# One attention-and-experts kernel: its beginning and self-attention in another order, and the experts' second product cut in two

## The chip, the cores and the metric

The kernel runs on one core of a Trainium2 chip. The number that counts is device time in microseconds (us) of one launch. The core has a matrix engine (TensorE, PE in the rows; its weight loads are PEld), a vector engine (VectorE, DVE), a scalar engine (ScalarE, ACT), GpSimd (POOL), and SyncE (SP), which here issues nearly all transfers (DMA). Each engine works through its own list of instructions in order; they meet only at semaphores, so a wait at the head of a list holds all that is behind it.

## The reference

```python
# x (8, 256, 256); ctx (8, 77, 256): two gated layers
x = x + tanh(g_xattn[0]) * L0_xattn(layernorm(x), ctx, ctx)   # 16 heads of 16
x = x + tanh(g_ffn[0])   * L0_ffn(layernorm(x))               # self-attention, then experts
x = x + tanh(g_xattn[1]) * L1_xattn(layernorm(x), ctx, ctx)
x = x + tanh(g_ffn[1])   * L1_ffn(layernorm(x))

# L0_ffn: heads of 8 in self-attention; the router picks 2 of 8 experts per token
mla = softmax(Q @ K.T / sqrt(8)) @ V  ->  @ o_w + o_b
w, i = top_k(softmax(mla @ router_w + router_b), 2)
moe  = sum over the 2 of  w * (gelu(mla @ w1[i] + b1[i]) @ w2[i] + b2[i])
return hs + 0.3 * moe
```

## The kernel before

The program has three stages with barriers between: attention (the cross attention of layer 0 and the self-attention of its feed-forward part), the experts, and layer 1. The change touches the first two.

*Attention.* There are 16 items: i = 0 to 7 are the batches in cross attention, i = 8 to 15 the same batches in self-attention. Each item passes through steps with short names. On the way in: `stats`, `rstd`, `xn` normalise x; `xT` transposes it (PE), `xTh` and `xTl` split it in a high and a low part (ACT, DVE), `qk` makes q and k, `qe` evicts them (ACT), `qd` is SP's sends that spread q over partitions. `first` and `max` are score products for the row maximum (L629), `firste` and `maxe` their reductions on DVE (L378), `mT`, `mTe` and `nd` transpose the maxima and send them into an extra row of q. Then `sc` are the score products for the softmax (L616), `ex` the exponentials (ACT), `pv` the products with V (L656), `ave` their eviction. On the way out: `at` transposes (L673), `te` divides by the sums (L385, L388), `aoT`, `o`, `oe` are the output projection, `moT`, `lg`, `lge` the router's logits. `w`, `wh` and `wl` load one expert weight and split it in a high and a low part (SP, ACT L502, DVE L327).

The items are software-pipelined. In iteration i the step `s` works on item i + AHEAD[s] (3 for stats, 2 for xT and first, 1 for max, 0 for sc, -1 for te), and the order of steps on each engine within an iteration is written out by hand in the strings of ORDER; `pipeline` walks them. A step's number is its part: an item of self-attention has sc0 to sc7, and first0, first1, max2 to max7. A product `sc r` uses two of the array's four groups of 32 rows, `max m` the other two when the numbers fit, so that an sc and the max that stands next to it can run side by side.

Ahead of the pipeline stand straight blocks of code, one for each engine, that transpose and split the context, split the weights of k, v and q, and make K and V of the context for all batches. Only behind them does `pipeline` begin, at iteration -3.

*Experts.* The tokens' two choices are sorted into 39 tiles of 128 rows. For each tile n PE does h (first product), y of tile n-1 (second product: four pieces of the inner dimension, three products each), t (the transposes of h of tile n) and x (the transposes of the inputs of tile n+2). ACT evicts h, and applies Gelu behind t; DVE evicts y of n-1 and then splits Gelu's result into e_gTh and e_gTl, two halves, for y of tile n.

Of the kernel before, what the change touches and what calls it, by code (L numbers as in the profile page):

```python
# [32 lines left out]
    3: "stats rstd xn", 2: "xT xTh xTl qk qe qd v ve first firste", 1: "max maxe mT mTe nd", 0: "sc ex pv ave w",  # L33
    -1: "at te aoT aoTh o oe rows moT moTh lg lge wh wl", -2: "gap gae gat gai"}.items() for w in words.split()}
# [5 lines left out]
def orders(pe, dve, act):  # L40
# [7 lines left out]
LAST_CROSS_ORDER = {  # L48
# [10 lines left out]
SELF_ORDER = orders(  # L59
# [3 lines left out]
END_ORDER = {0: orders("at aoT o moT lg", "gap0 te gat0 oe gai0", "gae0 aoTh moTh lge"), 1: orders("", "gap1 gat1 gai1", "gae1")}  # L63
ORDER = {i: CROSS_ORDER for i in range(-3, B - 2)}
# [46 lines left out]
def program(nc, t, out):  # L111
    ctx = ExitStack()
    with ctx:
# [81 lines left out]
        def attention():  # L195
# [5 lines left out]
            def tb(name, shape, dt=F32):  # L201
# [29 lines left out]
                "ca cb kone kd zero moe0 moe1 mh gap gae".split() + list(SELF.counts)  # L231
# [73 lines left out]
            for name in ("wk", "wv", "wq"):  # L305
# [23 lines left out]
            def dve_steps(dve):  # L329
# [84 lines left out]

                def per_expert(a):
                    return a.unsqueeze(2).to_broadcast([P, a.shape[1], E])
# [38 lines left out]
                return {"stats": stats_, "xn": xn_, "xTl": xTl, "ve": ve, "maxe": maxe, "firste": maxe, "te": te, "oe": oe, "wl": wl, "gap": gap, "gat": gat,  # L455
                        "gai": gai}

            def act_steps(act):
# [6 lines left out]
                def qe(f):  # L465
                    after(act, "pp", upto("pp", f + 1))
                    after(act, "qd", upto("qd", f))
                    for u in range(2):
                        ins = act.activation(qk[:, u, :], qk_ps[:, u, :], ACT.Identity, bias=bqk[kind_of(f).tag][:, u:u + 1])
# [33 lines left out]

                def gae(_, n):
# [14 lines left out]
                return {"xTh": xTh, "qe": qe, "mTe": mTe, "ex": ex, "ave": ave, "aoTh": aoTh, "moTh": moTh, "lge": lge, "wh": wh, "gae": gae}  # L519
# [55 lines left out]
            def pe_steps(pe):  # L575
# [13 lines left out]
                def qk_(f):  # L589
                    after(pe, "xTl", upto("xTl", f + 1))  # L590
                    for u in range(2):
# [1434 lines left out]
```

## Time and profile before

| | |
|---|---|
| median of 3 runs | 1211.2 us (1211.0 to 1216.9) |
| the profiled execution | 1211.81 us, its span 1210.0 us |
| PE busy | 965.3 us (80%) |
| DVE, ACT, POOL busy | 652.0 us (54%), 397.3 us (33%), 219.7 us (18%) |
| up to 68.33 us (first sc) | PE busy 36.04 us |
| 68.33 to 210.00 us, cross attention | PE busy 127.97 of 141.67 us |
| 281.26 to 450.10 us, most of self-attention | PE busy 146.68 of 168.84 us, mean granted clock 0.84 |
| 531.00 to 692.00 us, experts' tiles | PE busy 135.98 of 161.00 us, clock 0.97 |

A busy PE is not a PE at full speed: the granted clock is 1.00 (2.4 GHz) or 0.50 (1.2 GHz) at any one time. In a timeline row the columns are start and duration in us, engine, line, operation, the tile written, the tiles read, the shape, and in brackets how long the engine had been idle before it and what ended that. "issue" there means that no semaphore of the profile explains the wait. SPq rows are SP issuing a transfer. Rows of products that overlap start before the one ahead has ended.

### The profile page before, as it was taken

The page shows a single profiled execution, that of the slowest core. Times are in us where ns is not written, and L with a number is a line of the kernel's source. Part 1 is how long each engine was busy: PE and PEld are TensorE (multiplying, and loading weights), DVE is VectorE, ACT ScalarE, POOL GpSimd, SP SyncE. Part 2 cuts the span into 40 slices and gives each one's busy share as a digit, 9 for nine tenths or more (in the row PEclk, how much of TensorE's full clock was granted, in tenths as well). Part 3 has the DMA queues.
Part 4 walks back from the last instruction along what each step waited for, and adds up shares of the span by engine and source line. Part 5 has one row for each costly group of instructions (what it writes and reads, how often), then busy time and mean ns, then how long its engine had stood idle before and what let it go on. Part 6 is the DMA issues. An engine that isn't in the chain of part 4 may idle for free. (4 is left out here: it accounts for less than half of the span.)

```text
span 1210.0 us, 18647 instructions
## 1 busy us (share of the span) xinstructions
PE 965.3 (80%) x6296; PEld 703.7 (58%) x6296; DVE 652.0 (54%) x1529; ACT 397.3 (33%) x706; POOL 219.7 (18%) x261
## 2 busy tenths in 40 slices
PE   4688898898888887289999456889898889889773
PEld 3566676565555554168778223657575666657551
DVE  2323545555555431745555236667777767777643
ACT  2023443244444433144554111222223233322221
POOL 3031000000000000132221024141514243341200
PEclk9667989789888877589999777899999999999885
DMA  6200111001111100322221530000000001000000
GB/s 188 64 23 28 55 31 53 11 28 37 37 37 37 37 10 9 121 64 67 70 67 54 195 132 20 0 21 1 21 3 17 3 17 37 22 22 5 9 5 9
DMA packets 40107, 50.50 MB, mean 42 GB/s; under 512 B 6861, under 2 KB 32765, under 8 KB 39901
## 3 DMA queue, kind: packets, MB, share of 16 engines
q1 hardware_dynamic: 36621, 40.16, 10.1%
q0 software_dynamic: 3408, 9.31, 2.7%
q8 instruction: 47, 0.77, 0.3%
q14 instruction: 31, 0.25, 0.1%
HBM read 35.38 MB, written 9.31 MB: 37 GB/s over the span
## 5 line engine op out<-in xcount | busy, mean ns | idle before, releaser
L378 DVE TENSOR_REDUCE at_negmax<-ps 128x4 f32<-128x1024 f32 (+1 forms) x96 | 104.1, 1084 | 150.2 <-PE ps L629 149.5
L482 ACT ACTIVATE a_pt<-ps 128x1024 f32<-128x1024 f32 (+1 forms) x96 | 97.9, 1022 | 96.5 <-PE ps L616 96.2
L629 PE MATMUL ps<-at_k,at_q 32*128 32x256 f32 x512 | 87.2, 466 | 5.7 <-DVE at_negmax L378 5.7
L616 PE MATMUL ps<-at_q,at_k 32*128 32x256 f32 x512 | 87.5, 477 | 1.1 <-ACT a_pt L482 1.1
L524 POOL TENSOR_TENSOR rstd<-var,minus_half 128x2 f32<-128x2 f32 x16 | 11.2, 698 | 349.9 <-DVE var L337 349.9
L1081 PE MATMUL ps<-moe_w,e_gTh 128*128 x312 | 60.8, 293 | 11.6 <-DVE e_gTl L1164 11.5
L616 PEld LDWEIGHTS ps<-at_q,at_k 32*128 32x128 f32 x512 | 52.1, 224 | 28.1 <-issue 21.8
L1127 ACT ACTIVATE e_g<-ps,e_b 128x128 f32<-128x128 f32 x156 | 44.5, 368 | 70.3 <-PE ps L1072 70.3
L1081 PEld LDWEIGHTS ps<-moe_w,e_gTh 128*128 128x128 f32 x312 | 47.9, 188 | 28.1 <-issue 28.1
L1897 PE MATMUL ps<-c_xT,c_w 128*128 128x256 f32 x256 | 60.1, 396 | 3.6 <-DVE c_xT L1497 3.6
L1904 PE MATMUL ps<-c_w,c_hT 128*128 128x256 f32 x256 | 58.8, 384 | 3.9 <-ACT c_hT L1769 3.9
L1044 POOL DMA_INDIRECT e_xs<-mo_rows,e_ids x39 | 39.2, 1004 | 118.6 <-PE ps L1053 100.5
L629 PEld LDWEIGHTS ps<-at_k,at_q 32*128 32x128 f32 x512 | 51.5, 217 | 13.3 <-DVE at_negmax L378 10.4
L656 PE MATMUL ps<-a_pt,at_v 128*32 128x256 f32 x512 | 42.7, 460 | 19.9 <-issue 17.6
L1880 PE MATMUL ps<-c_gm,c_qT 128*128 128x256 f32 x256 | 58.5, 388 | 0.0
L1897 PEld LDWEIGHTS ps<-c_xT,c_w 128*128 128x128 f32 x256 | 50.9, 199 | 11.7 <-DVE c_xT L1497 4.3
L1447 POOL TENSOR_TENSOR c_qrn<-c_qss,minus_half 128x8 f32<-128x8 f32 x32 | 53.0, 1670 | 23.9 <-DVE c_qss L1589 23.7
L490 ACT ACTIVATE a_av<-ps 128x256 f32<-128x256 f32 (+1 forms) x48 | 21.8, 454 | 101.1 <-PE ps L656 101.0
L1904 PEld LDWEIGHTS ps<-c_w,c_hT 128*128 128x128 f32 x256 | 47.5, 190 | 11.5 <-ACT c_hT L1769 5.7
L1063 PE MATMUL ps<-moe_w,e_xTh 128*128 x156 | 53.2, 423 | 0.7 <-DVE e_xTl L1152 0.7
L1880 PEld LDWEIGHTS ps<-c_gm,c_qT 128*128 128x128 f32 x256 | 49.4, 196 | 6.7
L629 PEld LDWEIGHTS ps<-a_kk,at_q 32*128 32x128 f32 x512 | 42.1, 234 | 19.0 <-DMA at_q<-at_zeros 14.7
(302 smaller groups left out, 2110.0 us busy)
## 6 DMA issues: line engine op xcount, KB each, us to landing
moe_raw<-in_moe_w SPq DMA_DIRECT2D x16, 512.0 KB, 3.9
y_slots<-e_ys SPq DMA_DIRECT2D x39, 128.0 KB, 1.7
at_q<-at_qk SPq DMA_DIRECT2D x32, 64.0 KB
mo_rows<-a_tmp SPq DMA_DIRECT2D x8, 256.0 KB, 2.1
c_w<-in_l_w SPq DMA_DIRECT2D x2, 1024.0 KB, 12.3
out<-x SPq DMA_DIRECT2D x16, 128.0 KB, 1.7
x<-in_x SPq DMA_DIRECT2D x1, 1536.0 KB, 7.7
a_pt<-in_a_wk SPq DMA_DIRECT2D x4, 256.0 KB, 5.0
```

The lines of the kernel that those rows point to most:

```text
L378: dve.tensor_reduce(dst, src, X, ALU.max, negate=True).then_inc(s["maxe"], 1)
L482: act.activation(pt[0:k.NK, r % PT, :, :], ps[0:k.NK, b:b + 2, :], ACT.Exp, scale=float(k.hd) ** -0.5)\
L616: ins = pe.matmul(bank(g, 512, k.NK)[:, n * S:(n + 1) * S], keys(i, c, g)[:, kc * P:kc * P + k.NK], q[i % 3][band(g), c, :], start=True, s ...
L629: ins = pe.matmul(bank(MX + j)[:, o * w:(o + 1) * w], q[f % 3][band(g), c, tt * P:(tt + 1) * P], keys(f, c, g), start=True, stop=True)
L656: ins = pe.matmul(ps[band(g), PV, w * S:(w + 1) * S], values(i, kc, c * G + g), pt[0:k.NK, (2 * u + g // 2) % PT, g % 2, n * S:(n + 1) * S ...
L1063: ins = pe.matmul(h_ps[u], xT[a][:, u, kd, :], w1[b][:, bass.ds(e, 1), kd, :], start=(kd == 0 and m == 0), stop=(kd == KD - 1 and m == 2))
L1081: ins = pe.matmul(y_ps[u], gT[a][:, u, c, :], w2[b][:, bass.ds(e, 1), c, :], start=(c == 0 and m == 0), stop=(c == FK - 1 and m == 2))
L1127: ins = act.activation(g[:, u, c, :], hT_ps[u][:, c, :], ACT.Gelu, bias=b1[:, bass.ds(e, 1), c])
L1447: pool.tensor_tensor(dst, src, minus_half[0:r, 0:w], ALU.pow).then_inc(s[done], 1)
L1880: ins = pe.matmul(attended[tt], qT[:, tt, c, :], gm[:, c, :], start=(c == 0), stop=(c == IK - 1))
L1897: ins = pe.matmul(back[:, (c % 4) * S:(c % 4 + 1) * S], w1[:, kd, c * P:(c + 1) * P], xT2[:, kd, :], start=(kd == 0), stop=(kd == KD - 1))
L1904: ins = pe.matmul(attended[tt], hT[:, c, tt * P:(tt + 1) * P], w2[:, c, :], start=(c == 0), stop=(c == FK - 1))
```

## The change

It does three things. First, the straight blocks ahead of the pipeline become steps (`ct`, `kp`, `va`, `ctl`, `ked` and so on), with orders of their own for iterations -3 to -1, and SP loads x and wq first, then the context, wk and wv; the loads for self-attention move behind the first item's sends. The bodies of `ctl`, `ked`, `val`, `cth`, `kea`, `tanh`, `lows` and `highs` are those of the old blocks; V of the context now goes to banks 0 to 3. Second, in self-attention three steps change places and `wl` works one iteration later. Third, in the experts the last three of y's twelve products are issued behind the transposes t.

```diff
--- before.py
+++ after.py
-    -1: "at te aoT aoTh o oe rows moT moTh lg lge wh wl", -2: "gap gae gat gai"}.items() for w in words.split()}
+    3: "stats rstd xn whq wlq", 2: "xT xTh xTl qk qe qd v ve first firste ct cth ctl whk wlk kp ked kea whv wlv", 1: "max maxe mT mTe nd va val tanh", 0: "sc ex pv ave w",
+    -1: "at te aoT aoTh o oe rows moT moTh lg lge wh", -2: "wl gap gae gat gai"}.items() for w in words.split()}
...
+START_ORDER = {
+    -3: orders("", "stats wlq xn", "whq"),
+    -2: orders("xT ct qk kp first0", "xTl ctl wlk stats ked xn wlv firste0", "xTh cth whk qe kea whv"),
+    -1: orders("max1 xT va0 max2 qk va1 max3 va2 mT va3 first0", "maxe1 xTl val0 maxe2 stats val1 maxe3 val2 xn val3 firste0",
+               "xTh qe tanh mTe")}
...
 FIRST_SELF_ORDER = orders(
...
-    "te maxe2 xTl maxe3 maxe4 maxe5 oe maxe6 maxe7 stats firste0 xn firste1 ve",
+    "te maxe2 xTl maxe3 maxe4 maxe5 wl oe maxe6 maxe7 stats firste0 xn firste1 ve",
...
 SELF_ORDER = orders(
-    "sc0 max2 xT sc1 max3 qk sc2 max4 at pv0 sc3 max5 aoT sc4 max6 o pv1 sc5 max7 moT mT sc6 first0 lg pv2 sc7 first1 v pv3",
-    "maxe2 xTl maxe3 wl maxe4 te maxe5 maxe6 oe maxe7 stats firste0 xn firste1 ve",
-    "ex0 xTh ex1 qe wh ex2 ave0 ex3 aoTh ex4 ave1 ex5 moTh mTe ex6 lge ave2 ex7 ave3")
+    "sc0 max2 xT sc1 max3 qk sc2 max4 at sc3 pv0 max5 aoT sc4 max6 o pv1 sc5 max7 moT sc6 mT first0 lg pv2 sc7 first1 v pv3",
+    "maxe2 xTl maxe3 maxe4 te maxe5 wl maxe6 oe maxe7 stats firste0 xn firste1 ve",
+    "ex0 xTh ex1 qe ex2 ex3 ave0 aoTh wh ex4 ave1 ex5 moTh mTe ex6 lge ave2 ex7 ave3")
...
-            for name in ("wk", "wv", "wq"):
+            for name in ("wq", "wk", "wv"):
...
+                def va(_, n):
+                    pe.wait_ge(s["wl"], whole["wv"])
+                    pe.wait_ge(s["kea" if n % 2 else "ked"], NC - 1 + n // 2)
...
-                    sp.dma_start(cx[:, 0:4, :], cflat[0:512, :].rearrange("(a p) d -> p a d", p=P)).then_inc(s["ca"], 16)
+                    sp.dma_start(x[:, 0:4, :], xflat[:, 0:4, :]).then_inc(s["x0"], 16)
                     for n in range(len(pieces)):
                         if n >= 8:
                             sp.wait_ge(s["wl"], n - 7)
+                        if n == whole["wq"]:
+                            sp.dma_start(cx[:, 0:4, :], cflat[0:512, :].rearrange("(a p) d -> p a d", p=P)).then_inc(s["cx"], 16)
...
+                    sp.wait_ge(s["kd"], 1)
+                    pipeline("SP", sp_steps(sp), last=-2)
                     sp.dma_start(raw[0], t["b_wk"].rearrange("(k p) n -> p k n", p=P)).then_inc(s["wb"], 16)
...
-                    sp.wait_ge(s["kd"], 1)
-                    pipeline("SP", sp_steps(sp), last=0)
+                    pipeline("SP", sp_steps(sp), first=-1, last=0)
...
-            def y_(n, u, e):
-                after(pe, s["ye"], n - 1)
-                for c in range(FK):
+            def y_(n, u, e, cs):
+                if cs[0] == 0:
+                    after(pe, s["ye"], n - 1)
+                for c in cs:
...
-                ins.then_inc(s["y"], 1)
+                if cs[-1] == FK - 1:
+                    ins.then_inc(s["y"], 1)
...
-                    y_(n - 1, (n - 1) % 2, last)
+                    y_(n - 1, (n - 1) % 2, last, range(FK - 1))
                 t_(n, n % 2)
+                if n > 0:
+                    y_(n - 1, (n - 1) % 2, last, range(FK - 1, FK))
```

What stands in the engines' lists shows the moves. First SP in the beginning, around the first item's sends (`at_q` is q spread over partitions; `at_v` is borrowed as a buffer for the self-attention weights); before:

```order
L758 DMA at_v<-in_b_wk 128x2x512
L759 DMA at_v<-in_b_wq 128x2x512
L760 DMA at_v<-in_b_wv 128x2x256
L762 DMA at_b_bv<-in_b_bv 128x256
L762 DMA at_b_bo<-in_b_bo 128x256
L763 DMA at_b_wo<-in_b_wo 128x256
L764 DMA at_rw<-in_router_w 128x2x8
L765 DMA at_rb<-in_router_b 128x8
L768 DMA at_b_bqk<-in_b_bq 32x1 x4
L768 DMA at_b_bqk<-in_b_bk 32x1 x4
L540 DMA at_q<-at_qk 16x4x256 x4
L544 DMA at_q<-at_zeros 4x4x256
```

and in the changed kernel, where the same loads stand behind the first item's five sends and ahead of the second's:

```order
L864 DMA gates<-in_g_ffn 128x1 x2
L610 DMA at_q<-at_qk 16x4x256 x4
L614 DMA at_q<-at_zeros 4x4x256
L868 DMA at_v<-in_b_wk 128x2x512
L869 DMA at_v<-in_b_wq 128x2x512
L870 DMA at_v<-in_b_wv 128x2x256
L872 DMA at_b_bv<-in_b_bv 128x256
L872 DMA at_b_bo<-in_b_bo 128x256
L873 DMA at_b_wo<-in_b_wo 128x256
L874 DMA at_rw<-in_router_w 128x2x8
L875 DMA at_rb<-in_router_b 128x8
L878 DMA at_b_bqk<-in_b_bq 32x1 x4
```

The loads moved behind the first sends.

Next PE in an iteration of self-attention (the products of L616 are `sc`, of L629 `max`, of L656 `pv`, of L673 `at`, of L643 `mT`); before, from sc2 to sc4:

```order
L616 MATMUL ps<-at_q1,at_k1 128x256 x4
L629 MATMUL ps<-at_k2,at_q2 128x256 x4
L673 MATMUL ps<-ident,a_av 128x128 x8
L656 MATMUL ps<-a_pt,at_v1 32x256 x8
L616 MATMUL ps<-at_q1,at_k1 128x256 x4
L629 MATMUL ps<-at_k2,at_q2 128x256 x4
L683 MATMUL ps<-ident,at_ao 128x128 x2
```

and in the changed kernel (L690 is `sc`, L706 `max`, L733 `pv`, L750 `at`):

```order
L690 MATMUL ps<-at_q1,at_k1 128x256 x4
L706 MATMUL ps<-at_k2,at_q2 128x256 x4
L750 MATMUL ps<-ident,a_av 128x128 x8
L690 MATMUL ps<-at_q1,at_k1 128x256 x4
L733 MATMUL ps<-a_pt,at_v1 32x256 x8
L706 MATMUL ps<-at_k2,at_q2 128x256 x4
L760 MATMUL ps<-ident,at_ao 128x128 x2
```

sc3 moved ahead of pv0, so that it no longer stands beside max5.

Last DVE in the same iteration, from xTl on (`at_negmax` rows are `maxe`, `moe_w` is `wl`, the reciprocal and the row behind it `te`); before:

```order
L327 TENSOR_TENSOR a_xTl<-ps,a_xTh 128x512
L378 TENSOR_REDUCE at_negmax<-ps 128x2x2
L327 TENSOR_TENSOR moe_w<-moe_raw4,moe_w 128x1024
L378 TENSOR_REDUCE at_negmax<-ps 128x2x2
L385 RECIPROCAL at_rsum<-ps 128x32
L388 TENSOR_TENSOR at_ao<-ps,at_rsum 128x2x128
L378 TENSOR_REDUCE at_negmax<-ps 128x2x2 x2
```

and in the changed kernel:

```order
L333 TENSOR_TENSOR a_xTl<-ps,a_xTh 128x512
L384 TENSOR_REDUCE at_negmax<-ps 128x2x2 x2
L391 RECIPROCAL at_rsum<-ps 128x32
L394 TENSOR_TENSOR at_ao<-ps,at_rsum 128x2x128
L384 TENSOR_REDUCE at_negmax<-ps 128x2x2
L333 TENSOR_TENSOR moe_w<-moe_raw3,moe_w 128x1024
L384 TENSOR_REDUCE at_negmax<-ps 128x2x2
```

wl moved behind te and one more reduction, and it is the weight that was due an iteration earlier (moe_raw3 for moe_raw4).

## Rows read from the trace of the kernel before

**Rows 1.** Timeline of the beginning: start, duration, engine, line and tiles [idle before].
```profile
14.26 1.08 PE L903 MATMUL ps<-ident,a_av 128*128 128x128 f32 x4 [14.26 <-DMA at_a_bqk<-in_a_bq]
...
19.90 0.60 PE L294 MATMUL ps<-a_cTh,a_wkh 128*128 128x308 f32 x1 [1.74 <-DVE a_wkl L327]
...
22.95 0.43 SPq L758 DMA_DIRECT2D at_v<-in_b_wk  x1
...
29.40 0.28 PE L294 MATMUL ps<-a_wvh,a_cTh 128*77 128x256 f32 x1
...
33.00 1.81 SPq L768 DMA_DIRECT2D at_b_bqk<-in_b_bk  x4
...
35.93 0.73 DVE L332 BATCH_NORM_STATS2 stats<-x 128x6 f32<-128x256 f32 x2
...
38.95 0.65 PE L583 MATMUL ps<-ident,a_xn 128*128 128x128 f32 x4 [3.73 <-DVE a_xn L343]
...
44.90 2.53 SPq L540 DMA_DIRECT2D at_q<-at_qk  x4
...
49.78 1.99 PE L629 MATMUL ps<-a_kk,at_q 32*128 32x77 f32 x16 [5.84 <-DMA at_q<-at_zeros]
...
64.59 2.56 SPq L552 DMA_DIRECT2D at_q<-at_nm  x4
...
68.33 1.99 PE L616 MATMUL ps<-at_q,a_kk 32*77 32x256 f32 x8
```

**Rows 2.** Timeline of self-attention around pv0, PE and DVE.
```profile
309.78 1.94 PE L656 MATMUL ps<-a_pt,at_v 128*32 128x256 f32 x16 [3.13 <-issue]
...
331.82 1.13 PE L616 MATMUL ps<-at_q,at_k 32*128 32x256 f32 x8
...
335.38 0.48 PE L616 MATMUL ps<-at_q,at_k 32*128 32x256 f32 x2
...
336.47 1.09 PE L673 MATMUL ps<-ident,a_av 128*128 128x128 f32 x8
...
337.30 1.22 DVE L327 TENSOR_TENSOR moe_w<-moe_raw,moe_w 128x1024 fp32r<-128x1024 f32 x1 [2.19 <-ACT moe_w L502]
...
340.16 0.42 DVE L388 TENSOR_TENSOR at_ao<-ps,at_rsum 128x256 f32<-128x256 f32 x1
...
340.69 1.93 PE L656 MATMUL ps<-a_pt,at_v 128*32 128x256 f32 x16 [3.13 <-issue]
...
353.89 0.38 PE L643 MATMUL ps<-ident,at_negmax 128*16 128x128 f32 x2 [1.08 <-ACT at_aoT L517]
...
431.65 1.94 PE L656 MATMUL ps<-a_pt,at_v 128*32 128x256 f32 x16 [1.00 <-issue]
```

**Rows 3.** Busy time by stretch: PE, PEld, DVE, ACT, POOL, then clock, DMA, GB/s.
```profile
336.42:339.83 3.41, 1.14 (x12) 0.86 (x8) 2.46 (x3) 1.76 (x2) 0.00 (x0) 0.99 0.09 29
339.83:350.07 10.24, 9.38 (x56) 5.36 (x57) 3.13 (x4) 2.70 (x4) 0.00 (x0) 0.50 0.06 18
...
425.16:428.58 3.42, 2.95 (x24) 2.09 (x24) 2.28 (x2) 2.49 (x3) 0.00 (x0) 0.99 0.00 0
```

**Rows 4.** Timeline of one tile in the experts, PE and DVE.
```profile
581.14 0.40 PE L1081 MATMUL ps<-moe_w,e_gTh 128*128 x2
...
581.49 0.60 PE L1072 MATMUL ps<-ident,e_h 128*128 128x128 f32 x4
...
581.80 0.42 DVE L1171 TENSOR_TENSOR e_ys<-ps,e_b 128x256 f32<-128x256 f32 x1 [1.03 <-PE ps L1081]
...
582.89 0.29 DVE L1162 CAST e_gTh<-e_g 128x256 fp32r<-128x256 f32 x1 [0.66 <-ACT e_g L1127]
...
583.93 0.51 PE L1081 MATMUL ps<-moe_w,e_gTh 128*128 x2 [0.22 <-DVE e_gTl L1164]
```

**Rows 5.** Busy time of the first loads' stretch.
```profile
4.00:6.00 2.00, 0.00 (x0) 0.00 (x0) 0.00 (x0) 0.00 (x0) 2.00 (x3) 1.00 1.08 336
```

**Rows 6.** The page's DMA issues: count, KB each, us from issue to landing.
```profile
x<-in_x SPq DMA_DIRECT2D x1, 512.0 KB, 3.9
```

More of the change, by code:

```diff
@@ L467, in qe @@
                     after(act, "qd", upto("qd", f))
+                    if f == 0:
+                        act.wait_ge(s["cq"], 16 * G)
                     for u in range(2):
@@ L502, in wh, with highs, step, cth @@
                         act.activation(W[:, e, 2 * m, :], raw_weights(e, m), ACT.Copy).then_inc(s["mh"], 1)
+                def highs(first, name):
+                    def step(_):
+                        if name == "wk":
+                            act.wait_ge(s["zw"], 1)
+                        for n in range(whole[first] if first else 0, whole[name]):
+                            act.wait_ge(s[f"w{n % 8}"], 16 * (n // 8) + 16)
+                            act.activation(pieces[n][0], staged_used(n), ACT.Copy).then_inc(s["wh"], 1)
+                    return step
+                def cth(_):
+                    for n in range(5):
+                        act.wait_ge(s["cT"], n + 1)
+                        w = P if n < 4 else B * SC - 512
+                        src = bank(n % 2, KD * P).rearrange("p (k s) -> p k s", k=KD)[:, :, 0:w]
+                        act.activation(cT[0][:, :, n * P:n * P + w], src, ACT.Copy).then_inc(s["cTh"], 1)
+                def kea(_):
+                    act.wait_ge(s["ca"], 16 * NBK)
+                    for c in range(NC):
+                        act.wait_ge(s["kp"], 2 * c + 2)
+                        act.activation(kk[:, c, 4 * SC:], bank(2 * (c % 2) + 1, 4 * SC), ACT.Identity,
+                                       bias=bk[:, c:c + 1]).then_inc(s["kea"], 1)
+                def tanh(_):
+                    act.wait_ge(s["gate"], 64)
+                    act.activation(gates[:, :], gates[:, :], ACT.Tanh).then_inc(s["tanh"], 1)
                 def gae(_, n):
@@ L795, in _ @@
                     ins.then_inc(s["zw"], 1)
+                    pipeline("POOL", pool_steps(pool), last=-3)
                     pool.memset(zeros[:, :], 0.0)
@@ L802, in _ @@
                     pool.drain()
-                    pipeline("POOL", pool_steps(pool), last=-2)
+                    pipeline("POOL", pool_steps(pool), first=-2, last=-2)
                     pool.affine_select(out=ident16[:, :], in_=ident16[:, :], compare_op=ALU.not_equal, fill=1.0,
@@ L865, in _ @@
                     dve.wait_ge(s["x1"], 16)
+                    pipeline("DVE", dve_steps(dve), first=-1, last=-1)
                     dve.wait_ge(s["tanh"], 1)
-                    pipeline("DVE", dve_steps(dve), first=-1, last=4)
+                    dve.wait_ge(s["cv"], 32)
+                    pipeline("DVE", dve_steps(dve), first=0, last=4)
                     dve.wait_ge(s["cb"], 16 * (5 + 2 * G))
@@ L906, in _ @@
-                    pe.wait_ge(s["cTl"], 5)
-                    pe.wait_ge(s["wl"], whole["wk"])
-                    for n in range(2 * NC):
-                        c, half = n // 2, n % 2
-                        cols = slice(half * 4 * SC, (half + 1) * 4 * SC)
-                        if n >= 4:
-                            pe.wait_ge(s["kea" if half else "ked"], c - 1)
-                        product(pe, bank(2 * (c % 2) + half, 4 * SC),
-                                [lambda kd, a=a: wk["a_"][a][:, kd, c * P:(c + 1) * P] for a in range(2)],
-                                [lambda kd, a=a: cT[a][:, kd, cols] for a in range(2)], KD).then_inc(s["kp"], 1)
@@ L1108, in _ @@
                 last, e = e, following
-            y_(N - 1, (N - 1) % 2, last)
+            y_(N - 1, (N - 1) % 2, last, range(FK))
         @block.scalar
```

172 lines of the change are left out of this document (86 added, 86 removed).

## The prediction

> **What bounds the kernel now.** I read the page first, then busy time by stage, then the timelines of three places, and the granted clock beside the second. The reader is to see three places in which TensorE (PE), the busiest engine, stands still for a reason that an order can change.
>
> The beginning: the timeline shows that the context and the weights of K and V come first. PE starts at 14.26 us, when the last small bias DMA is in; the K products run from 19.90 to 29.40, and only at 35.93, after the V products, does VectorE (DVE) take the first statistics of x. The first scores for a softmax (sc0, L616) stand at 68.33 [rows 1].
>
> The self-attention period: in each iteration PE does the output transposes ("at", L673, from 336.47) and then waits 3.13 us for pv0 (L656, 340.69). DVE, in its queue order, first splits an expert weight (wl, 1.22 us from 337.30), then takes a maximum, and only then makes the `te` that pv0 needs, which ends at 340.58 [rows 2]. The clock makes it dearer: in the stretch with the wait PE was busy 1.14 of 3.41 us, and the 10.24 us behind it were granted 0.50, that is 1.2 GHz [rows 3].
>
> The experts: in each tile's steady step PE waits 0.22 us before the second product, for the low half of the activations (e_gTl) [rows 4].
>
> **The change part by part.** *Beginning.* Hardly anything is computed or loaded less (four bias DMAs become one); the order changes, so the term is a new time for the first sc0 against 68.33. x is now issued first; the same transfer took 3.9 us from issue [rows 6], so I put its landing at 5. Behind it come wq (1.05 MB), the context (0.63 MB) and wk (1.05 MB); the loads moved 336 GB/s [rows 5], so 3.1, 1.9 and 3.1 us: landings near 8.1, 10.0 and 13.1. From the statistics to the first transposes of x it took 3.0 us (35.93 to 38.95); now the four wq splits stand in DVE's queue between them, and the last waits for 8.1, so the transposes are at about 9.5. Behind them on PE come the context's transposes with the splits that they wait for (14.26 to 19.90 before, 5.6 us) and the q product (less than half of the 5.95 us from 38.95 to 44.90), which lies mostly beside the wk splits. The K products begin near 17.5 and end, at 9.5 us as before [rows 1], at 27. Meanwhile SP sends q0 from about 19, well before it is needed.
>
> Then one round is left to sc0: maximum products, transposes and q product of the second pair, the four V products, the row of the maxima. Before, first maximum product to sc0 took 18.55 us (49.78 to 68.33) without the V products, which now fill waits of that round. Walked through on PE at 2.4 GHz: firste0 behind xn and the wv split on DVE until 29.2; max1 1.05, transposes 0.6, V 1.4, max2 1.05, q product 1.6, which gives 34.9; 0.85 for the eviction, 3.2 for SP's five sends, 1.2 for the landing (as from 67.15 to 68.33 for the row of maxima) [rows 1]: the second first0 near 41, the maxima's sends of 2.56 end beside it and land near 43. At 1.2 GHz throughout, the same PE work is 21.4 us from 29.2, two more for first0, and sc0 stands near 52.7. PE's wait of over a microsecond for firste0 makes some low clock likely; I take 46, between the two. **Gain 22 us; bounds 15.6 and 26.**
>
> SP is the queue to watch. The loads for self-attention (22.95 to 34.81, 11.9 us of issuing [rows 1]) move behind q0's sends and ahead of q1's. After q0, at about 22.5, they end near 34.4; q1 is ready at 35.8. So they are hidden with 1.4 us to spare; each microsecond beyond that is paid once. POOL's memsets move behind the first rstd; they end near 15 and are first needed by the V eviction near 32.
>
> *Self-attention.* wl goes behind te and one maximum more, sc3 ahead of pv0, sc6 ahead of mT; wl also comes an iteration later, so it no longer waits for its high half on ScalarE. I walked an iteration from sc0 with durations like those of rows 2. "at" ends at 7.4. DVE's maxe4 starts 0.1 after max4's end and te follows, 2.1 us in all to pv0, so pv0 may start at 8.6 instead of 10.7; sc3 alone takes 1.13 [rows 2] and fills 7.4 to 8.5: the wait shrinks from 3.13 to 0.1. mT's wait of 1.08 [rows 2] becomes 0.1 with sc6 in it. The price: sc3 with max5, and sc6 with first0, no longer stand side by side. Such a pair, on different rows of the array, takes 1.09 (335.38 to 336.47), each alone 1.13 [rows 2]: 2 times 1.17, 2.3 us more. wl now falls beside max6, which ends as wl does: hidden. A step of 30.9 (pv0 at 309.78 to pv0 at 340.69), less the two waits and half of the 10.24 at the low clock [rows 2, 3], is 21.5 of PE work; with 2.3 for the pairs and 1.4 for the short waits that the walk leaves, 25.2.
>
> The Trainium skill, "TensorEngine Tiling (Array Packing)", section Key Properties, speaks against this part: different tiles run in parallel, and a change of tiling mode drains the array. The trace shows the first in its 1.09 for a pair [rows 2]. By the rule the two broken pairs add three changes of mode; no run here shows a drain by itself. The solo figure of 1.13 runs from start to end, so it holds one already, and by either reading the step stays at 25.2.
>
> The four steps from 309.78 to 431.65 took 121.9 us [rows 2]; four at 25.2 are 100.8, a gain of 21.1. The same wait stands in two earlier iterations, where I set 4 for both (the first has a wl that it lacked). Against it I set 4.1 us for a clock that still falls now and then: it fell behind a stretch with PE busy 2.95 of 3.42 us, of single score and maximum products [rows 3]. **Gain 21; bounds 5** (the clock falls as often as now, only the waits go) **and 26.**
>
> *Experts.* Three of the twelve products, 0.35 us (581.14 to 581.49), move behind the transposes, so Gelu and the e_gTl chain come 0.35 earlier. What is late next: the eviction of y on DVE now comes behind transposes and three products, 0.44 later than its 581.80, so it ends at 582.66, where the first cast (582.89) could start at 582.54 [rows 4]. Some 0.15 of the 0.35 is lost; e_gTl is still 0.2 earlier, against a wait of 0.22. 36 steady steps by 0.2 are 7. **Bounds 0** (the wait is the start-up behind a semaphore, paid wherever it ends) **and 8.6** (39 by 0.22).
>
> Sum, against the profiled execution's own 1211.8 us (span 1210.0, 1.8 around it): 1211.8 - 22 - 21 - 7 = 1161.8. The median shown is 0.6 lower, so 1161. The stages behind the experts hold the same instructions in the same order.
>
> **The rivals.** *The clock still falls in each self-attention iteration.* For it: the stretch of 2.95 in 3.42 [rows 3], and that sc and max stand alone more often. Against: what preceded the drops in the steady iterations was the long wait that goes. The self part is then worth 5 to 8 instead of 21: 1175. Beside it the Trainium skill, "TensorE: Matmul & The Clock Gate", section "A second HAM failure mode: psum-queue depth-cycling", tells of a clock that swings on short idles between groups of products; by that rule this rival would hold, and the time be 1175.
>
> *The beginning is held.* q1 waits behind the loads, or the low clock holds to 52.7: 15.6 instead of 22, 1167.
>
> *The first cross iterations speed up too.* sc0 at 68.33 itself took 1.99, the low clock's time [rows 1]. If the busier start lets the clock come up earlier, some 10 us more over two iterations: 1151. Against: PE still waits about 2 us for the maxima right ahead of sc0.
>
> *Slower.* Single sc and max products keep the clock at 1.2 GHz through whole self iterations. The 23.8 us of products in a step are then at most 47.6, some 17 more than a step now; with all five so, 85 less the other parts' 29 is 56 slower: 1267. It decides from the third iteration on, since each of the others still gains 5. Against: in the step shown the clock came back within 10.24 us while PE did the same kind of work [rows 3].
>
> *The change does not do what it says:* only if te weren't what pv0 waits for; against it the 0.11 us between te's end and pv0's start [rows 2].
>
> **How the numbers follow.** Forecast 0.55 (own range 1150 to 1170); clock still falls 0.18, 1175; beginning held 0.12, 1167; cross iterations faster 0.10, 1151; slower 0.03; no effect 0.02. With all parts at their upper bounds the time is 1151, with the cross iterations 1141; with all at their lower, 1191. The range 1140 to 1183 leaves out the slower case, no effect and the rare sum of all lower bounds, some 10 in 100, and 10 more for errors in the walk. Half a percent, 6 us, is about what a measurement of this kernel can tell from no change: faster 0.95, same 0.02, slower 0.03.
>
> **What would show it.** Right: the first sc0 near 46 us; less than 0.5 us before pv0 in the self iterations, pv0 to pv0 near 25, hardly any stretch at 0.50 there; expert steps 0.2 us shorter. Wrong: a new wait for at_q's DMA before first0; a low clock in self iterations without a long wait ahead of it; 0.2 us before the second product in the experts still; a first sc0 past 53.

## The result: 1163 us, and the profile after

| | before | after |
|---|---|---|
| median | 1211.1 us (1210.5 to 1216.9, 4 runs) | 1163.1 us (1153.6 to 1169.0, 4 runs) |
| the profiled execution | 1211.8 us, span 1210.0 | 1169.0 us, span 1167.2 |

The ratio is 0.9586, with a 95% interval of 0.9515 to 0.9657: 48 us faster, where 50 were forecast. The profiled execution of after is the slowest of its four, so its trace accounts for 42.8 us. Where they come from is read by following the same instruction through both traces:

| start of, us | before | after | gain so far |
|---|---|---|---|
| first sc0 | 68.33 | 49.44 | 18.9 |
| output transposes (`at`) of the second item | 115.97 | 100.70 | 15.3 |
| pv0 of the first self-attention item | 251.72 | 237.17 | 14.6 |
| pv0 of the seventh self-attention item | 431.65 | 387.90 | 43.8 |
| first second product of the experts | 524.71 | 478.13 | 46.6 |
| end of the span | 1210.0 | 1167.2 | 42.8 |

So in this execution the beginning gave 18.9 and the cross iterations gave 4.3 of them back; the self-attention period brought 29.2 up to its seventh item and 2.8 more up to the experts; the experts and what follows cost 3.8. The traces of six experiments whose beginning is that of after (e1, e2, e4, e7, e10, e11, below) have the first sc0 at 46.99 to 47.36, a gain of 21, and, where the first self-attention item's pv0 stands at 227.81 to 231.42, still have 20.3 to 23.9 of it there. The profiled execution of after is a late one of its kind.

*The beginning.* Timeline of after, rows chosen as in [rows 1] (start, duration, engine, line and tiles, idle before). Where a view ends inside a group of products, its row counts those up to there, as the last one here does (x6 of the 8 of sc0):

```profile
4.59 0.75 DVE L338 BATCH_NORM_STATS2 stats<-x 128x6 f32<-128x256 f32 x2 [4.59 <-DMA x<-in_x]
...
6.91 3.52 POOL L907 MEMSET a_vall<- 128x4096 f32 x1
...
8.75 0.39 DVE L333 TENSOR_TENSOR a_wql<-a_pt,a_wqh 128x128 fp32r<-128x128 f32 x1 [0.28 <-ACT a_wqh L552]
9.06 4.19 DVE L349 TENSOR_SCALAR a_xn<-x,mv,rstd 128x256 f32<-128x256 f32 x1
...
10.36 2.75 POOL L909 MEMSET at_q<- 128x1024 f32 x3
...
13.83 1.09 PE L653 MATMUL ps<-ident,a_xn 128*128 128x128 f32 x4 [13.83 <-DVE a_xn L349]
...
21.29 0.46 PE L300 MATMUL ps<-a_cTh,a_wkh 128*128 128x308 f32 x1
...
22.46 2.54 SPq L610 DMA_DIRECT2D at_q<-at_qk  x4
...
30.11 1.12 PE L706 MATMUL ps<-a_kk,at_q 32*128 32x77 f32 x16 [0.70 <-ACT a_kk L566]
...
31.72 1.81 SPq L878 DMA_DIRECT2D at_b_bqk<-in_b_bk  x4
...
35.99 1.99 PE L706 MATMUL ps<-a_kk,at_q 32*128 32x77 f32 x16
...
45.63 2.57 SPq L622 DMA_DIRECT2D at_q<-at_nm  x4
...
49.44 0.88 PE L690 MATMUL ps<-at_q,a_kk 32*77 32x256 f32 x6 [1.62 <-issue]
```

x landed at 4.59 (5 in the prediction), and SP's loads ended at 33.5 ahead of the second q's sends (34.4 forecast, hidden). But one xn instruction, which takes 0.40 us elsewhere, took 4.19 beside GpSimd's memsets (the split at 8.75, beside one of them too, took its usual 0.39), and everything behind it on PE stands 4 us later than forecast: transposes of x at 13.83 instead of 9.5, K products from 21.29 instead of 17.5. A third maximum product group took 1.99 instead of the 1.12 of the first: low clock.

*Busy time by stretch*, columns as in [rows 3]: the cross iterations behind the first sc0, then the four steps of self-attention from pv0 to pv0 that stand in [rows 2] from 309.78 to 431.65:

```profile
51.30:99.10 47.80, 46.30 (x278) 33.29 (x280) 12.46 (x27) 13.32 (x20) 15.08 (x45) 0.50 0.08 26
...
287.84:387.90 100.06, 98.55 (x976) 66.36 (x977) 60.33 (x83) 51.28 (x78) 2.09 (x3) 1.00 0.14 44
```

The first line is where the beginning's gain shrinks: 47.8 us at 1.2 GHz, with PE busy 46.30 of them; before had some 33 at 1.2 GHz between its first sc0 and the `at` of the second item. The second is the self-attention period: no time at 1.2 GHz (granted clock 1.00), PE busy 98.55 of 100.06 us, and 100.06 where before took 121.87 [rows 2].

*Around pv0*, timeline of after:

```profile
335.75 1.09 PE L750 MATMUL ps<-ident,a_av 128*128 128x128 f32 x8
...
336.77 1.13 PE L690 MATMUL ps<-at_q,at_k 32*128 32x256 f32 x8
...
337.50 0.42 DVE L394 TENSOR_TENSOR at_ao<-ps,at_rsum 128x256 f32<-128x256 f32 x1
...
338.02 1.07 PE L733 MATMUL ps<-a_pt,at_v 128*32 128x256 f32 x16
...
341.34 1.22 DVE L333 TENSOR_TENSOR moe_w<-moe_raw,moe_w 128x1024 fp32r<-128x1024 f32 x1
...
363.12 1.07 PE L733 MATMUL ps<-a_pt,at_v 128*32 128x256 f32 x16
```

sc3 fills the place between `at` and pv0, pv0 has no bracket (no wait) where it had 3.13, wl comes 3.3 us later than pv0, and pv0 to pv0 is 25.10 us (25.2 forecast).

*The experts*, timeline of after, the tile that answers to [rows 4]:

```profile
540.11 0.60 PE L1113 MATMUL ps<-ident,e_h 128*128 128x128 f32 x4
540.46 0.48 PE L1123 MATMUL ps<-moe_w,e_gTh 128*128 x2
...
541.21 0.42 DVE L1216 TENSOR_TENSOR e_ys<-ps,e_b 128x256 f32<-128x256 f32 x1 [1.48 <-PE ps L1123]
...
541.95 0.30 DVE L1207 CAST e_gTh<-e_g 128x256 fp32r<-128x256 f32 x1 [0.31 <-issue]
542.32 0.42 DVE L1209 TENSOR_TENSOR e_gTl<-e_g,e_gTh 128x256 fp32r<-128x256 f32 x1
...
542.99 0.51 PE L1123 MATMUL ps<-moe_w,e_gTh 128*128 x2 [0.30 <-DVE e_gTl L1209]
...
544.15 0.60 PE L1113 MATMUL ps<-ident,e_h 128*128 128x128 f32 x4
```

and of before, the transposes of two tiles in a row:

```profile
541.95 0.60 PE L1072 MATMUL ps<-ident,e_h 128*128 128x128 f32 x4
...
545.90 0.60 PE L1072 MATMUL ps<-ident,e_h 128*128 128x128 f32 x4
```

The wait before the second product is 0.30 us, not gone, and longer than the 0.22 before. From transposes to transposes it is 4.04 us; before it was 3.95 (541.95 to 545.90). From the first tile's transposes to the last one's, 38 steps, it is 155.17 us (474.46 to 629.63) where it was 151.40 (521.04 to 672.44). The cast starts 0.31 us after the eviction of y has ended, and what ended that idle time is no semaphore ("issue"); before, the cast waited 0.66 for ScalarE [rows 4].

### The profile page after: what moved, and what is told of

Its sections match the earlier page's. It is cut to its first block and busy times, and to the rows that moved or that the text cites. A ratio compares the mean times of both kernels' runs of the same rounds, so it can differ in the third digit from the quotient of the medians.

```text
span 1167.2 us, 18634 instructions
## 1 busy us (share of the span) xinstructions
PE 954.6 (82%) x6281; PEld 700.5 (60%) x6296; DVE 654.8 (56%) x1529; ACT 397.8 (34%) x706; POOL 219.8 (19%) x261
## 5 line engine op out<-in xcount | busy, mean ns | idle before, releaser
L706 PE MATMUL ps<-at_k,at_q 32*128 32x256 f32 x512 | 76.0, 416 | 5.3 <-DVE at_negmax L384 5.3
L1123 PE MATMUL ps<-moe_w,e_gTh 128*128 x312 | 65.9, 304 | 15.6 <-DVE e_gTl L1209 15.4
L690 PE MATMUL ps<-at_q,at_k 32*128 32x256 f32 x512 | 77.2, 431 | 1.1 <-ACT a_pt L524 1.1
L1123 PEld LDWEIGHTS ps<-moe_w,e_gTh 128*128 128x128 f32 x312 | 47.8, 188 | 32.1 <-issue 32.1
L690 PEld LDWEIGHTS ps<-at_q,at_k 32*128 32x128 f32 x512 | 46.6, 200 | 22.0 <-issue 17.0
L1492 POOL TENSOR_TENSOR c_qrn<-c_qss,minus_half 128x8 f32<-128x8 f32 x32 | 53.1, 1673 | 23.9 <-DVE c_qss L1634 23.7
L706 PEld LDWEIGHTS ps<-at_k,at_q 32*128 32x128 f32 x512 | 45.4, 191 | 16.5 <-DVE at_negmax L384 9.5
L1216 DVE TENSOR_TENSOR e_ys<-ps,e_b 128x256 f32<-128x256 f32 x39 | 16.6, 425 | 57.6 <-PE ps L1123 57.6
L706 PEld LDWEIGHTS ps<-a_kk,at_q 32*128 32x128 f32 x512 | 41.2, 226 | 8.9 <-DMA at_q<-at_zeros 2.9
L532 ACT ACTIVATE a_av<-ps 128x256 f32<-128x256 f32 (+1 forms) x48 | 21.8, 454 | 70.6 <-PE ps L733 70.4
```

The lines of the kernel that those rows point to most:

```text
L690: ins = pe.matmul(bank(g, 512, k.NK)[:, n * S:(n + 1) * S], keys(i, c, g)[:, kc * P:kc * P + k.NK], q[i % 3][band(g), c, :], start=True, s ...
L706: ins = pe.matmul(bank(MX + j)[:, o * w:(o + 1) * w], q[f % 3][band(g), c, tt * P:(tt + 1) * P], keys(f, c, g), start=True, stop=True)
L1123: ins = pe.matmul(y_ps[u], gT[a][:, u, c, :], w2[b][:, bass.ds(e, 1), c, :], start=(c == 0 and m == 0), stop=(c == FK - 1 and m == 2))
L1492: pool.tensor_tensor(dst, src, minus_half[0:r, 0:w], ALU.pow).then_inc(s[done], 1)
```

## The experiments

Eleven kernels in three groups: e1 to e4, e5 to e8, and e9 to e11. The runs of before in the same group had medians of 1213.0, 1211.7 and 1211.5 us (11 runs each), and each ratio is to them. Each kernel was run six times.

### The self-attention period: which edit takes the wait away

**e4: the old strings, wl one iteration later.** The three strings of SELF_ORDER go back; `wl` stays at -2.

```diff
-    "sc0 max2 ... at sc3 pv0 max5 aoT sc4 max6 o pv1 sc5 max7 moT sc6 mT first0 ...",
-    "maxe2 xTl maxe3 maxe4 te maxe5 wl maxe6 ...",
-    "ex0 xTh ex1 qe ex2 ex3 ave0 aoTh wh ex4 ...")
+    "sc0 max2 ... at pv0 sc3 max5 aoT sc4 max6 o pv1 sc5 max7 moT mT sc6 first0 ...",
+    "maxe2 xTl maxe3 wl maxe4 te maxe5 maxe6 ...",
+    "ex0 xTh ex1 qe wh ex2 ave0 ex3 aoTh ex4 ...")
```

> The changed kernel with the three order strings of self-attention as they were before; of that part only the splitting of the expert weight one iteration later stays. Theory A: the wait before pv0 was long because the weight's split waited for ScalarE's half of the same iteration; an iteration later it falls into VectorE's idle time ahead of maxe4 by itself. Then the wait is 1.15 us instead of 3.13 (the transposes' end to te), the pairs of score products stand, the steps from pv0 to pv0 are 24.8 us if the clock holds, and the time is within 3 us of the changed kernel's (1160 to 1165); if waits of 1.1 us suffice to lower the clock, steps of 26 to 28 and up to 15 us more. Theory B: the order of the strings is what counts; then the wait is 3 us again, steps 30, time about 1187.

Measured: 1157.9 us (1157.5 to 1164.2), ratio 0.9546 (0.9507 to 0.9586). The wait at pv0 is 1.18 us, and pv0 to pv0 is 25.22 (330.46 to 355.68). The one iteration does it; the reordered strings add nothing that can be measured: the median is 2 us below theory A's band, and its interval overlaps those of e3 and of the changed kernel.

**e6: the kernel before, with wl one iteration later and nothing else.**

```diff
-    -1: "at te aoT aoTh o oe rows moT moTh lg lge wh wl", -2: "gap gae gat gai"
+    -1: "at te aoT aoTh o oe rows moT moTh lg lge wh", -2: "wl gap gae gat gai"
...
-    "te maxe2 xTl maxe3 maxe4 maxe5 oe maxe6 ...
+    "te maxe2 xTl maxe3 maxe4 maxe5 wl oe maxe6 ...
```

> The kernel before with one edit: wl works one iteration later (its word moves in AHEAD, and stands in the first self order behind maxe5); no string of SELF_ORDER, nothing of the beginning and of the experts is changed. Theory A (the wait for pv0 came from wl waiting for its high half in the same iteration): pv0 to pv0 near 25 us, waits at pv0 near 1.1, a gain of 18 to 24, 1187 to 1193. Theory B (it needs the new beginning or the new strings as well): steps stay near 30, time above 1203.

Measured: 1184.6 us (1174.3 to 1189.7), ratio 0.9743 (0.9685 to 0.9802): 27 us by the medians from moving one step, and 2 below theory A's band. The six runs lie in two groups, three from 1174.3 to 1180.0 and three from 1189.3 to 1189.7, and the median lies between them. Timeline around one pv0, from a run of the second group:

```profile
352.89 1.22 DVE L327 TENSOR_TENSOR moe_w<-moe_raw,moe_w 128x1024 fp32r<-128x1024 f32 x1
...
354.35 1.09 PE L673 MATMUL ps<-ident,a_av 128*128 128x128 f32 x8
...
356.09 0.43 DVE L388 TENSOR_TENSOR at_ao<-ps,at_rsum 128x256 f32<-128x256 f32 x1
...
356.62 1.07 PE L656 MATMUL ps<-a_pt,at_v 128*32 128x256 f32 x16 [1.18 <-ACT a_pt L482]
```

wl stands in its old place in DVE's list but has nothing to wait for (its high half is an iteration old), so it starts 1.46 us ahead of `at`, where it started 0.83 behind it [rows 2], and `te` comes close behind `at`. The 1.18 that are left lie between the end of `at` (355.44) and the end of `te` (356.52), 0.10 ahead of pv0; the ScalarE step that the bracket names had ended at 356.06. At the seventh pv0 this trace is at 409.10 against 431.65, 22.6 us ahead; the gain of the first group is larger by some 10 us, and no trace of it was kept.

**e7: the new strings, wl in its old iteration.**

```diff
-    -1: "at te aoT aoTh o oe rows moT moTh lg lge wh", -2: "wl gap gae gat gai"
+    -1: "at te aoT aoTh o oe rows moT moTh lg lge wh wl", -2: "gap gae gat gai"
```

> The changed kernel with wl back in its old iteration; the three new strings of SELF_ORDER stay. Theory A (either edit takes te from behind the waiting wl, so either is enough): waits at pv0 under 0.5 us, a step of 25 to 26, time within 4 us of the changed kernel, 1159 to 1167. Theory B (only the later iteration counts, because wl still waits for its high half and holds the reductions behind it): steps near 28 to 30, 1175 to 1187.

Measured: 1161.3 us (1160.2 to 1168.5), ratio 0.9586 (0.9539 to 0.9633), the same as the changed kernel. Timeline:

```profile
306.93 0.42 DVE L394 TENSOR_TENSOR at_ao<-ps,at_rsum 128x256 f32<-128x256 f32 x1
...
307.46 1.07 PE L733 MATMUL ps<-a_pt,at_v 128*32 128x256 f32 x16
...
311.36 1.23 DVE L333 TENSOR_TENSOR moe_w<-moe_raw,moe_w 128x1024 fp32r<-128x1024 f32 x1 [0.49 <-ACT moe_w L544]
```

wl still waits for its high half (0.49), but now behind `te`. So either edit alone is enough, and the second one brings nothing that can be measured. The wait came from an instruction that stood at the head of DVE's list and waited for ScalarE, with `te` behind it.

### The experts: why the step got longer

**e1: y whole again**, the rest as changed.

```diff
-                    y_(n - 1, (n - 1) % 2, last, range(FK - 1))
+                    y_(n - 1, (n - 1) % 2, last, range(FK))
                 t_(n, n % 2)
-                if n > 0:
-                    y_(n - 1, (n - 1) % 2, last, range(FK - 1, FK))
```

> The changed kernel with the experts' second product whole again (all twelve products ahead of the transposes); the rest as changed. Theory A: the split lengthens a tile's step from 3.945 to 4.035 us, because VectorE loads the expert's number into a register between the eviction of y and the first cast, and this load (0.31 us idle between them in the trace of the changed kernel) now stands on the path. Then the step is 3.945 again and the time 3.3 us (36 steps by 0.09) below the changed kernel's: about 1160. Theory B: the lost time of the experts is not the split's, but comes from the stage's start or its clock; then the step stays at 4.03 and the time at 1163.

**e2: the split stays, VectorE loads the tile's expert number ahead of the eviction of y.** `expert(dve, n)` reads the number of the expert from SBUF into a register; it stood between the eviction and the first cast in before and after alike.

```diff
             for n in range(N):
+                following = expert(dve, n)
                 if n > 0:
                     y_(n - 1, (n - 1) % 2, last)
-                last = expert(dve, n)
+                last = following
                 t_(n, n % 2)
```

> The changed kernel with the split kept, and VectorE's load of the expert's number moved ahead of the eviction of y, where it waits anyway. Theory A (the register load is on the path): the first cast follows the eviction at once, 0.27 us earlier, the wait of 0.30 before the second product falls to 0.03, the step to 3.77 us, the time to about 1153 (36 steps by 0.27 is 9.7). Theory C: the eviction of y behind the last three products is itself what is late, or the mixing of transposes into the sum costs PE time; then the step stays between 3.95 and 4.03 and the time above 1160.

Measured: e1 1159.0 us (1155.2 to 1163.7), ratio 0.9557 (0.9514 to 0.9600); e2 1149.5 us (1147.0 to 1159.5), ratio 0.9484 (0.9438 to 0.9530). In e1 the step is 3.95 again and the wait 0.23. Timeline of a tile in e2:

```profile
543.51 0.60 PE L1113 MATMUL ps<-ident,e_h 128*128 128x128 f32 x4
...
544.62 0.42 DVE L1216 TENSOR_TENSOR e_ys<-ps,e_b 128x256 f32<-128x256 f32 x1 [1.46 <-PE ps L1123]
...
544.96 0.32 DVE L1207 CAST e_gTh<-e_g 128x256 fp32r<-128x256 f32 x1
...
545.36 0.43 DVE L1209 TENSOR_TENSOR e_gTl<-e_g,e_gTh 128x256 fp32r<-128x256 f32 x1
...
546.03 0.50 PE L1123 MATMUL ps<-moe_w,e_gTh 128*128 x2
```

The 0.31 us in front of the cast are gone with the load moved, the second product has no wait, and the next transposes stand at 547.20: a step of 3.69. Over 38 steps that is 9.9 us against e1's 3.95 (the 38 steps took 151.50 in e1 and 141.43 in e2), and 9.4 were measured between the two medians. So the split is worth what the prediction had at its upper bound, 8.6, once the load is out of its way, and a loss of about 0.09 a step (3.4 us) with the load where it was. No run moved the load with y whole; there the first cast waits 0.66 for ScalarE (e1, as in [rows 4]), longer than the 0.31 of the load, so it should gain nothing, which is argued and not shown.

### The beginning: what holds the first sc0

**e3: GpSimd's memsets behind the first xn.**

```diff
                     pipeline("POOL", pool_steps(pool), last=-3)
+                    pool.wait_ge(s["xn"], 1)
                     pool.memset(zeros[:, :], 0.0)
```

> The changed kernel with GpSimd's memsets of zeros, V and q held until the first normalisation of x is done. Theory A: the first normalisation (two instructions, 4.62 us instead of 0.73) waits for GpSimd's memsets, not for its data. Then it takes 0.75 us and ends near 9.8 instead of 13.7, the first transposes of x stand near 10 instead of 13.83, the first sc0 3 to 4 us earlier than 49.4, and the time is 3 us lower, give or take what the clock does behind it (5 us). Theory B: the loads into SBUF slow it; then the duration stays above 4 us and nothing moves.

Measured: 1163.1 us (1158.5 to 1171.8), ratio 0.9579 (0.9535 to 0.9624). Timeline:

```profile
8.97 0.72 DVE L349 TENSOR_SCALAR a_xn<-x,mv,rstd 128x256 f32<-128x256 f32 x2
...
15.15 4.72 SPq L864 DMA_DIRECT2D gates<-in_g_xattn  x2
...
23.53 0.66 SPq L614 DMA_DIRECT2D at_q<-at_zeros  x1
...
28.28 1.12 PE L706 MATMUL ps<-a_kk,at_q 32*128 32x77 f32 x16 [2.86 <-DMA at_q<-at_zeros]
...
49.05 1.09 PE L690 MATMUL ps<-at_q,a_kk 32*77 32x256 f32 x8 [1.38 <-issue]
```

Two xn take 0.72 us instead of 4.62, and the transposes of x stand at 9.84: the mechanism is shown. The time is not: the head start ends in a new wait of 2.86 us for the first q's sends, which SP issued behind four small gate loads, the clock falls behind that wait (30.1 to 40.4 us), and sc0 is where the profiled run of after has it, 1.7 to 2.1 later than in the six traces that kept the memsets where they were (46.99 to 47.36). So in these traces the head start was more than lost.

**e5: e3, and the gate loads behind the loads for self-attention.**

```diff
-                    for i, g in enumerate(("g_xattn", "g_ffn")):
-                        ...
                     sp.wait_ge(s["kd"], 1)
                     pipeline("SP", sp_steps(sp), last=-2)
...
+                    for i, g in enumerate(("g_xattn", "g_ffn")):
+                        ...
                     pipeline("SP", sp_steps(sp), first=-1, last=0)
```

> The changed kernel with the memsets behind the first xn (as e3) and, new, the four gate loads of SP behind the second item's loads instead of ahead of the first q's sends. In e3 the first transposes of x were 4 us earlier but first0 then waited 2.86 us for at_q, whose sends SP issued only at 20.95, behind 5.6 us of gate loads, though q was evicted at 18.38. Theory A (the 4 us stopped at SP's queue): q's sends near 18.5, first0 near 25.5 with a wait under 0.5 us, first sc0 near 45 instead of 49; of these 4 us at most 4 reach the end, 1156 to 1163. Theory B (the second pair's round is set by something else, the clock or DVE): sends earlier, but sc0 still within 1 us of 49, time as the changed kernel, 1163.

Measured: 1163.5 us (1159.4 to 1170.2), ratio 0.9602 (0.9552 to 0.9651). Theory A fell: the sends were issued 3 us earlier (17.96 to 21.19), yet first0 stands at 27.43.

```profile
13.50 0.43 SPq L860 DMA_DIRECT2D x<-in_x  x1
...
20.53 0.66 SPq L614 DMA_DIRECT2D at_q<-at_zeros  x1
...
27.43 1.12 PE L706 MATMUL ps<-a_kk,at_q 32*128 32x77 f32 x16 [2.71 <-DMA at_q<-at_zeros]
```

From the last send to first0 it is 6.2 us; in the page of this run the second load of x (1536 KB) takes 11.6 us from issue to landing, so it is under way until about 25. sc0 stands at 48.18, later than in those six traces.

**e9: e8 (below), and the second load of x behind the first q's sends.**

```diff
-                    sp.dma_start(x[:, 4:, :], xflat[:, 4:, :]).then_inc(s["x1"], 16)
...
                     pipeline("SP", sp_steps(sp), last=-2)
+                    sp.dma_start(x[:, 4:, :], xflat[:, 4:, :]).then_inc(s["x1"], 16)
```

> The combination e8 with one more edit: SP issues the second load of x (1536 KB, 11.6 us from issue to landing in e5) behind the first q's sends instead of ahead of them. In e5 and e8 those sends were issued by 21.2, yet first0 still waited 2.5 to 2.7 us for at_q until 27.3, and the clock fell behind that wait, 10.3 us long. Theory A (the sends wait in the DMA engines behind the load of x): at_q lands before 24.7, first0 near 25.5 with a wait under 0.9 us, no low clock from 29 to 39, first sc0 near 44 to 46; at most 4 us at the end, 1145 to 1153 against e8's 1156.3. Theory B (at_q's landing takes 6 us for its own many small packets): first0 stays near 27, sc0 near 48, time as e8.

Measured: 1136.2 us (1131.2 to 1142.2), ratio 0.9376 (0.9346 to 0.9406), the lowest median of this study. Timeline:

```profile
21.14 0.66 SPq L614 DMA_DIRECT2D at_q<-at_zeros  x1
21.85 0.44 SPq L863 DMA_DIRECT2D x<-in_x  x1
...
26.07 1.12 PE L706 MATMUL ps<-a_kk,at_q 32*128 32x77 f32 x16 [0.70 <-ACT a_kk L566]
28.08 1.12 PE L706 MATMUL ps<-a_kk,at_q 32*128 32x77 f32 x16 [0.89 <-DVE at_negmax L384]
...
45.34 0.88 PE L690 MATMUL ps<-at_q,a_kk 32*77 32x256 f32 x6 [1.64 <-issue]
```

The sends now land before they are needed: first0 waits 0.70 us for a K eviction instead of the transfer, and sc0 stands at 45.34. So q's sends had waited behind the load of x. Of theory A two points missed. The clock still fell, from 29.9 to 36.7, though for 6.8 us instead of 10.2. And the time is 20 us below e8's median, where sc0 came 2.8 us earlier (48.12 in e8): the rest can't be put down to the sends, since e8's runs lie far apart (below) and its traced one took 1136.3.

**e10: the reordered beginning alone**, that is the changed kernel with the strings, wl and y as before (the edits of e4, e7 and e1 together).

> The changed kernel with the self-attention period and the experts as before (old strings, wl in its old iteration, y whole): the reordered beginning alone. Theory A (the parts add): first sc0 near 48 as in the changed kernel, waits of 3.13 at pv0 as before, and the 19 to 21 us that sc0 gained reach the end less what the cross iterations give back, 1190 to 1197. Theory B (the cross iterations and the self period give the head start back): above 1203.

Measured: 1187.2 us (1182.9 to 1197.0), ratio 0.9827 (0.9790 to 0.9865), 3 us below theory A's band, with sc0 at 47.32 and 3.13 us at pv0 as before. That is 24 us for the beginning alone by the medians (16 to 25 by the interval of the ratio); with 27 for wl alone (24 to 38) and 4 lost in the experts (the changed kernel's 1163.1 against e1's 1159.0, which are of different groups) it makes 47 of the 48: the parts add, as far as medians with such spreads can show it.

### Together

**e8: the edits of e2, e4 and e5. e11: those of e2 and e4.**

> What the runs so far point to, together: the changed kernel with the expert number loaded ahead of the eviction of y (e2), the memsets and the gate loads later (e5), and the old strings of SELF_ORDER with wl one iteration later (e4). Theory A (the parts add): e2's 1149.5, less up to 4 for the beginning, less 0 to 2 for the strings: 1143 to 1149, expert step 3.77, first sc0 near 45. Theory B (what the beginning gains is given back in the cross iterations, whose clock decides there): 1149 to 1153.

> e2 (expert number loaded ahead of the eviction of y) and e4 (old strings of SELF_ORDER, wl one iteration later) together, with the beginning as changed. Theory A (e8's three edits of the beginning bring nothing at the end, and may cost by the low clock behind first0's wait): 1146 to 1153, not slower than e8. Theory B (e8's earlier start counts): 1157 or more, slower than e8's 1156.3.

Measured: e8 1156.3 us (1136.3 to 1163.8), ratio 0.9508 (0.9449 to 0.9567), outside both theories by its median; e11 1141.1 us (1135.8 to 1153.2), ratio 0.9423 (0.9382 to 0.9465), below theory A's band. These medians can't be set against each other: e8 has two runs at 1136.3 and 1143.9, with a mean granted clock of 0.90, and four from 1155.9 to 1163.8, with 0.885 to 0.892; e11 has three from 1135.8 to 1136.9, with 0.91, and three from 1145.3 to 1153.2, with 0.893 to 0.899. The low runs of the two agree, so e5's edits of the beginning bring nothing that shows without e9's, and that they cost is not shown. With e9's the median is 5 us under e11's, in one group of runs, but e11's three low runs lie in the middle of e9's six (1131.2 to 1142.2): what these edits are worth at the end stays open. So does why e8's six runs lie 27 us apart: what is known is that the high ones had more time at 1.2 GHz, and the one trace of e8 is of its fastest run, 1136.3.

## Why the prediction was right, point by point

**The time and the sum.** 1161 was forecast, 1163.1 measured. Of its three terms the beginning held, the experts had the wrong sign, and self-attention gave more than was put down. By the medians of the runs that have one part each it is 24 instead of 22, 27 instead of 21 and 4 lost instead of 7 gained. That the sum came out within 2 us is in part luck: two errors of opposite sign, +6 and -11, nearly cancel.

**The beginning (22).** Right in mechanism and size: 24 us alone (e10), and 20.3 to 23.9 at the first self-attention item in six traces. In the profiled run sc0 gained 18.9 and not 22. The step that failed is "the transposes are at about 9.5": it counted the splits of wq in DVE's queue, but not that xn would run beside memsets that the change had moved to just that place. The sentence "POOL's memsets move behind the first rstd; they end near 15" saw the move and priced only who needs their result. e3 shows that the 4 us would not have reached sc0 in any case: the load of x came next (e5, e9). The other part of the difference is the clock, as the prediction had it between 43 and 52.7: e1 and e2 begin like the changed kernel, kept 2.4 GHz up to 48 us, and have sc0 at 46.99 and 47.05, while the profiled run lost it from 34.1 to 41.0. The bound of 52.7 does not follow from the walk as written: the products listed there are 5.7 us at 2.4 GHz, 11.4 at 1.2, and the 21.4 comes out only with max3 and the other three V products, which the walk had left to the waits (an estimate from its own durations: 2 times 1.05 and 4.2). Its 41 for the second first0 is 40.2 by its own terms.

**SP's queue.** The loads moved past q1 were hidden, as said. But the prediction watched the wrong end: what q0 was behind (the second load of x above all, since the gate loads alone moved first0 by under a microsecond, 28.28 to 27.43) decides as soon as xn is quicker.

**Self-attention (21).** Right in its steps: 25.1 against 25.2, no wait at pv0 and none at mT, a single sc of 1.13 as in the walk. The term was too small: the four steps gained 21.8 (21.1 in the prediction) and the two ahead of them 4.0 and 3.4 (4 for both together), 29.2 in all, and the 4.1 set against it was not paid, since the granted clock was 1.00 from 235 to 398 us. The rival "The clock still falls in each self-attention iteration" is out, and what the prediction drew for it from the Trainium skill, "TensorE: Matmul & The Clock Gate", section "A second HAM failure mode: psum-queue depth-cycling", did not come about here: short idles between groups of products were left (PE idle 1.5 us in 100), and the granted clock stayed at 1.00. What the prediction did not see is that the change had two cures for one wait: e4, e6 and e7 show each alone to be enough. The price of the broken pairs, 2.3 us a step, shows in e4 as a draw: there the pairs are kept, and waits of 1.18 at pv0 and 1.09 at mT are there, 25.22 against 25.10.

**The experts (7).** Wrong in sign: -3.8 over the 38 steps. The prediction's own sign of being wrong, 0.2 us before the second product still, is there with 0.30. The step that failed is "it ends at 582.66, where the first cast (582.89) could start at 582.54 ... e_gTl is still 0.2 earlier". It let the cast start when the eviction ends. Between the two stood a register load, 0.31 us, that the trace before could not show as a wait, since it lay inside the 0.66 us of waiting for ScalarE [rows 4]. Once Gelu came earlier, that cover was gone. e2 confirms it: with the load moved, the split gains 9 to 10 us over e1.

**The other rivals.** q1 was not held by the loads; sc0 past 49, in the profiled run, is the low clock's share of the case in which the beginning is held. Nothing but the experts became slower in a way that all traces show. Faster cross iterations did not come true in the profiled run (4.3 us given back), but these iterations differ between executions of the same code: the low clock behind the first sc0 lasted 47.8 us there and 34.1 in e1 and e2, whose code up to there is the same. What ends it earlier in one execution than in another was not found.

## What to carry to other kernels

When a wait goes, list what was hidden inside it: instructions that a trace does not count as busy (a register load) stand in the engine's list all the same, and become the next wait. Before reordering more, look for the one instruction that waits at the head of a list with a needed one behind it: giving its input an iteration more is a small edit, and here worth as much as the whole reordering around it. When work is brought forward, check each shared thing that it now runs beside (a GpSimd memset, a long load ahead of small sends in the transfer engines), since a head start that ended in one of these bought nothing here (e3, e5).

## What the runs showed of the hardware

- One kind of VectorE instruction beside GpSimd memsets: the first xn (TENSOR_SCALAR) took 4.19 us instead of 0.40, and ended at 13.25, just after the last of the at_q memsets (13.11). With the memsets behind it, two take 0.72 (e3). It is not so for every VectorE instruction: the splits of wq (TENSOR_TENSOR) at 7.39, 8.07 and 8.75, beside the same a_vall memset, took 0.39 to 0.40. The Trainium skill, "SBUF — State Buffer", section "SBUF: two separate sides", says of the port pair that VectorE and GpSimd share that it is "an exclusive lock, not a bandwidth split". The trace agrees for xn, and xn was let in by none of the places between the a_vall memset and the three of at_q behind it.
- A register load on VectorE between two instructions costs 0.31 us there, shown as idle time that nothing released (after; gone in e2).
- q's sends (four of 64 KB and the zeros), issued behind a load of 1536 KB, landed about 6 us after the last of them was issued (e5); ahead of it they were there in less than 4.3 (21.80 to 26.07, e9, where PE waited for something else), and in before, with no load under way, in 1.65 (48.13 to 49.78).
- The clock fell to 1.2 GHz behind PE waits of 2.5 to 2.9 us (e3, e5, e8), but also from 29.9 to 36.7 in e9, behind waits of 0.70 and 0.89; behind the same two waits it fell in after and did not fall in e1 and e2. In the first cross iterations it stayed there for 34 us (e1, e2, PE busy 98% of it) to 48 us (after, 97%). What brings it back stays open.
